# Attention with x transposed by the host, value products of eight heads in one bank, and row-maximum transfers issued ahead of the stack loads

### Which function is being tuned?

```python
def _L0_attn_ref(x, w_qkv, w_out):
    qkv = jnp.einsum('bse,ef->bsf', x, w_qkv)
    qkv = qkv.reshape(b, s, 3, H, D).transpose(2, 0, 3, 1, 4)
    q, k, v = (qkv[0], qkv[1], qkv[2])
    scores = jnp.einsum('bhsd,bhtd->bhst', q, k) * scale
    attn = jax.nn.softmax(scores, axis=-1)
    out = jnp.einsum('bhst,bhtd->bhsd', attn, v)
    out = out.transpose(0, 2, 1, 3).reshape(b, s, e)
    return jnp.einsum('bse,ef->bsf', out, w_out)
...
x = _layernorm(x + _L0_attn_ref(x, L0_attn_w_qkv, L0_attn_w_out), axis=-1)
```

### What does the change do?

The host passes x transposed as well, and the kernel loads xT directly, without x_stage, the transposes (task `xT`) and ScalarE's copy. In the value products two heads share a weight tile of 32 columns: one head fills columns 0 to 8 (values and the column of ones), the other columns 9 to 17, and the rest is zero. All eight units of a half of the heads accumulate into the one bank, so that a batch has two raw copies, two transposes of raw outputs (`norm0`, `norm1`) and two reciprocals in place of four; each normalisation now has two multiplies, and the value copy on ScalarE is in two parts. The table `AT` has nine tasks in place of twelve. On the SyncE queue the transfers of the next batch's first maxima (`rows`) now stand ahead of the first stack load. The start waits for each weight by itself.

```diff
@@ -121,13 +123,15 @@
...
-    AT = {"xT": 1, "norm3": 2, "outT": 3, "max1": 4, "q": 6, "proj": 7, "k": 8, "norm0": 9, "v": 10,
-          "norm1": 11, "max0": 12, "norm2": 14}
+    AT = {"norm1": 2, "outT": 3, "max1": 4, "q": 6, "proj": 7, "k": 9, "norm0": 10, "max0": 12, "v": 14}
     STATS = AT["proj"] + 4
...
-    RAW_AFTER = {0: 0, 1: AT["norm3"] + 1, 2: AT["norm0"] + 1, 3: 0}
-    PRO = 8
+    PRO = 6
+    PER_BATCH = len(AT)
+
+    def by_half(b):
+        return v_ones[b][:, :, :, :].rearrange("p t (q s j) w -> p (t q) s j w", s=2, j=GROUP)
...
@@ -203,9 +206,9 @@
...
     def _(sp):
-        sp.dma_start(w_qkv[:, :], wqkv_dram).then_inc(load_w, 16)
-        sp.dma_start(w_out[:, :], wout_dram).then_inc(load_w, 16)
-        sp.dma_start(ident[:, :], ident_dram).then_inc(load_w, 16)
+        sp.dma_start(w_qkv[:, :], wqkv_dram).then_inc(load_qkv, 16)
+        sp.dma_start(ident[:, :], ident_dram).then_inc(load_ident, 16)
+        sp.dma_start(w_out[:, :], wout_dram).then_inc(load_out, 16)
...
@@ -252,12 +255,12 @@
...
                 parts_to_dram(b + 2, c)
-
-                sp.wait_ge(scores_b, TILES_B * b + TILES_B // 2)
-                stack_load(b + 2, c, 0)
             if b < BATCH - 1:
...
             if b < BATCH - 2:
+
+                sp.wait_ge(scores_b, TILES_B * b + TILES_B // 2)
+                stack_load(b + 2, c, 0)
                 sp.wait_ge(scores_b, TILES_B * b + TILES_B)
...
@@ -268,11 +271,16 @@
...
         for b in (0, 1):
-            pool.dma_start(x_stage[b][:, :, :], x_tok[b]).then_inc(load_x[b], 16)
+            pool.dma_start(xT[b][:, :], xT_dram[b]).then_inc(load_x[b], 16)
         nc.gpsimd.memset(w_r[:, :], 0.0).then_inc(w_r_zero, 1)
...
         for b in (0, 1):
-            nc.gpsimd.memset(v_ones[b][:, :, :, :], 1.0).then_inc(v_ones_set, 1)
+            nc.gpsimd.memset(v_ones[b][:, :, :, :], 0.0).then_inc(v_zero_set, 1)
+        for b in (0, 1):
+            pool.wait_ge(v_zero_set, b + 1)
+            for sub in range(2):
+                last = nc.gpsimd.memset(by_half(b)[:, :, sub, :, sub * (D + 1) + D:sub * (D + 1) + D + 1], 1.0)
+            last.then_inc(v_ones_set, 1)
...
@@ -326,7 +334,8 @@
...
-                pool.dma_start(x_stage[c][:, :, :], x_tok[b + 2]).then_inc(load_x[c], 16)
+                pool.wait_ge(misc_wr, 3 if b == 0 else tasks_before(b - 1, AT["v"]) + 1)
+                pool.dma_start(xT[c][:, :], xT_dram[b + 2]).then_inc(load_x[c], 16)
             for qk in (0, 1):
...
@@ -346,17 +355,12 @@
...
                 pe.wait_ge(misc_rd, tasks_before(of, i) + 1)
-            elif place % RING_BANKS == SPARE_BANK:
+            elif (len(RING) * b + place) % RING_BANKS == SPARE_BANK:
                 pe.wait_ge(misc_rd, PRO)
-        def t_xT(b, c, bank):
+        def t_qk(b, c, bank, qk):
             pe.wait_ge(load_x[c], 8 * (b - c) + 16)
-            for t in range(ST):
-                last = nc.tensor.transpose(bank[:, t * P:(t + 1) * P], x_stage[c][:, t, :], ident[:, :])
-            last.then_inc(misc_wr, 1)
-
-        def t_qk(c, bank, qk):
             nc.tensor.matmul(bank, w_qkv[:, qk * E:(qk + 1) * E], xT[c][:, :],
...
@@ -372,11 +376,11 @@
...
-        def t_norm(b, g, bank):
-
-            pe.wait_ge(raw_done, NG * b + g + 1)
+        def t_norm(b, half, bank):
+
+            pe.wait_ge(raw_done, 2 * b + half + 1)
             for t in range(ST):
-                last = nc.tensor.transpose(bank[:, t * P:(t + 1) * P], out_raw[g % 2][:, t * P:(t + 1) * P],
+                last = nc.tensor.transpose(bank[:, t * P:(t + 1) * P], out_raw[half][:, t * P:(t + 1) * P],
                                            ident[:, :])
...
@@ -420,32 +424,31 @@
...
                 pe.wait_ge(mrow_in[u // (UNITS // 2)], 96 * b + 96)
-            nc.tensor.matmul(exp_bank(n), k_tail[c][rows_of(j % 2), 2 * g + j // 2, t * P:(t + 1) * P],
+            nc.tensor.matmul(exp_bank(b, n), k_tail[c][rows_of(j % 2), 2 * g + j // 2, t * P:(t + 1) * P],
                              q_tail[c][rows_of(j % 2), 2 * g + j // 2, :], start=False, stop=True).then_inc(scores_b, 1)
...
             pe.wait_ge(exp_done, TILES_B * b + GROUP * u + GROUP)
-            if t == 0 and (b, g) != (0, 0):
-
-                pe.wait_ge(raw_done, NG * b + g)
+            if u % HALF == 0 and (b, u) != (0, 0):
+
+                pe.wait_ge(raw_done, 2 * b + u // HALF)
             for j in range(GROUP):
                 mm = nc.tensor.matmul(pv_ps[VW * j:VW * (j + 1), :], v_ones[v_slot][:, t, g * GROUP + j, :],
-                                      probs[u % 2][:, j, :], start=(t == 0), stop=(t == ST - 1))
+                                      probs[u % 2][:, j, :], start=(u % HALF == 0), stop=(u % HALF == HALF - 1))
             mm.then_inc(pv_done, 1)
-        pe.wait_ge(load_w, 48)
+        pe.wait_ge(load_qkv, 16)
         for b in (0, 1):
-            n = 4 * b
-            for i, product in enumerate(("xT", "q", "k", "v")[:4 if b == 0 else 3]):
+            n = 3 * b
+            for i, product in enumerate(("q", "k", "v")[:3 if b == 0 else 2]):
                 pe.wait_ge(misc_rd, n + i)
-                if product == "xT":
-                    t_xT(b, b, spare_bank)
-                elif product == "v":
+                if product == "v":
                     t_v(b, spare_bank)
                 else:
-                    t_qk(b, spare_bank, 0 if product == "q" else 1)
+                    t_qk(b, b, spare_bank, 0 if product == "q" else 1)
+        pe.wait_ge(load_ident, 16)
         for pair in range(LEAD // 2):
...
@@ -469,27 +472,27 @@
...
             claim(b, task_place[u])
-            bank = task_bank(u)
-            if task == "xT":
-                t_xT(b + 2, c, bank)
-            elif task == "q":
-                t_qk(c, bank, 0)
+            bank = task_bank(b, u)
+            if task == "q":
+                t_qk(b + 2, c, bank, 0)
             elif task == "k":
-                t_qk(c, bank, 1)
+                t_qk(b + 2, c, bank, 1)
             elif task == "v":
...
                 t_max(b, 1, bank)
-            elif task == "norm3":
-                t_norm(b - 1, 3, bank)
+            elif task == "norm1":
+                t_norm(b - 1, 1, bank)
             elif task == "outT":
...
             elif task == "proj":
+                if b == 1:
+                    pe.wait_ge(load_out, 16)
                 t_proj(bank)
             else:
-                t_norm(b, int(task[-1]), bank)
+                t_norm(b, 0, bank)
...
@@ -553,7 +552,10 @@
...
             act.wait_ge(misc_wr, count + 1)
-            nc.scalar.copy(v_ones[c][:, :, :, 0:D], bank.rearrange("p (t h d) -> p t h d", t=ST, h=H)).then_inc(misc_rd, 1)
+            split = bank.rearrange("p (a s j d) -> p a s j d", s=2, j=GROUP, d=D)
+            for sub in range(2):
+                last = nc.scalar.copy(by_half(c)[:, :, sub, :, sub * (D + 1):sub * (D + 1) + D], split[:, :, sub, :, :])
+            last.then_inc(misc_rd, 1)
...
@@ -573,32 +575,29 @@
...
-        def e_raw(b, g, count):
-            act.wait_ge(pv_done, 16 * b + 4 * g + 4)
+        def e_raw(b, half, count):
+            act.wait_ge(pv_done, UNITS * b + HALF * half + HALF)
             act.wait_ge(misc_wr, count)
-            nc.scalar.copy(out_raw[g % 2][:, :], pv_ps[:, :]).then_inc(raw_done, 1)
+            nc.scalar.copy(out_raw[half][:, :], pv_ps[:, :]).then_inc(raw_done, 1)
         for b in (0, 1):
-            n = 4 * b
-            e_xT(b, n, spare_bank)
+            n = 3 * b
             for qk in (0, 1):
...
                     act.wait_ge(parts_out, 32 * PARTS)
-                e_part1(qk, n + 1 + qk, spare_bank)
-                e_whole(b, qk, n + 1 + qk, spare_bank)
+                e_part1(qk, n + qk, spare_bank)
+                e_whole(b, qk, n + qk, spare_bank)
             e_part2(b, 0)
...
                 act.wait_ge(v_ones_set, 2)
-                e_v(b, n + 3, spare_bank)
+                e_v(b, n + 2, spare_bank)
         e_max(0, 0, PRO - 1, spare_bank)
...
         def side_copy(b, c, u, task):
-            count, bank = tasks_before(b, u), task_bank(u)
-            if task == "xT":
-                e_xT(c, count, bank)
-            elif task == "q":
+            count, bank = tasks_before(b, u), task_bank(b, u)
+            if task == "q":
                 e_whole(b + 2, 0, count, bank)
...
@@ -623,13 +622,13 @@
...
                     side_copy(b, c, u, task)
-                if u % ST == 0 and u > 0:
-                    e_raw(b, u // ST - 1, tasks_before(b, RAW_AFTER[u // ST - 1]))
+                if u == HALF:
+                    e_raw(b, 0, tasks_before(b, 0))
                 elif u == 0 and b > 0:
-                    e_raw(b - 1, NG - 1, tasks_before(b, RAW_AFTER[NG - 1]))
+                    e_raw(b - 1, 1, tasks_before(b, 0))
         batches(body)
-        e_raw(BATCH - 1, NG - 1, end)
+        e_raw(BATCH - 1, 1, end)
...
@@ -663,17 +662,20 @@
...
         def by_head(bank):
```

(70 more changed lines are left out.)

### What does the profiler show before the change?

One profiled execution on the slowest core, in us unless ns is written; L12 is line 12 of the kernel. 1 busy time (PEld: TensorE's weight loads), 2 busy tenths in 40 slices (PEclk: granted clock), 3 DMA queues, 4 the chain that ended last, 5 costly groups with the idle time before them and its releaser, 6 DMA issues. The chain is left out here.

```text
span 1076.9 us, 19194 instructions
## 1 busy us (share of the span) xinstructions
PE 999.5 (93%) x7032; PEld 387.3 (36%) x7032; DVE 850.3 (79%) x1860; ACT 736.3 (68%) x1406; POOL 307.8 (29%) x310
## 2 busy tenths in 40 slices
PE   4799999999999999999999999999999877599994
PEld 1123333332333233233333233333322445477773
DVE  3798888989898988989898989889894679612176
ACT  2057878787887878787778878787878653043446
POOL 4102132130303031230303031321001003776588
PEclk9999999999999999999999999999999999789997
DMA  3824354526244343536253443535100454222255
GB/s 129 224 60 144 56 147 96 143 75 134 97 102 133 67 136 75 154 77 153 89 110 115 84 135 66 146 91 136 16 12 2 127 176 166 70 42 28 22 157 156
DMA packets 103213, 111.76 MB, mean 104 GB/s; under 512 B 14160, under 2 KB 88144, under 8 KB 103120
## 3 DMA queue, kind: packets, MB, share of 16 engines
q1 hardware_dynamic: 98128, 103.64, 36.3%
q0 software_dynamic: 4992, 6.90, 3.5%
HBM read 57.61 MB, written 52.10 MB: 102 GB/s over the span
## 5 line engine op out<-in xcount | busy, mean ns | idle before, releaser
L646 DVE TENSOR_REDUCE neg_max<-max_ps 128x1 f32<-128x512 f32 x1024 | 657.0, 679 | 102.4 <-PE max_ps L405 99.6
L531 ACT ACTIVATE probs<-ring_ps 128x512 f32<-128x512 f32 x1024 | 545.9, 601 | 140.6 <-PE ring_ps L423 140.4
L405 PE MATMUL max_ps<-k_main,q_main 64*128 64x512 bf16 x1024 | 387.9, 393 | 12.4 <-DMA k_tail<-qk_rows 6.0
L423 PE MATMUL ring_ps<-q_tail,k_tail 64*128 64x512 bf16 x1024 | 316.3, 379 | 1.0 <-DMA q_tail<-max_part 0.9
L413 PE MATMUL ring_ps<-q_main,k_main 64*128 64x512 bf16 x1024 | 312.1, 382 | 1.5 <-ACT probs L531 0.6
L434 PE MATMUL pv_ps<-probs,v_ones 128*32 128x512 f32 x2048 | 272.8, 605 | 0.8 <-ACT probs L531 0.8
L413 PEld LDWEIGHTS ring_ps<-q_main,k_main 64*128 64x128 bf16 x1024 | 67.5, 94 | 273.9 <-ACT probs L531 231.0
L405 PEld LDWEIGHTS max_ps<-k_main,q_main 64*128 64x128 bf16 x1024 | 95.9, 94 | 123.6 <-DVE neg_max L646 70.5
L291 POOL CAST part<-whole 128x512 bf16<-128x512 f32 x28 | 17.0, 606 | 370.2 <-ACT whole L547 370.2
L423 PEld LDWEIGHTS ring_ps<-q_tail,k_tail 64*128 64x128 bf16 x1024 | 95.4, 95 | 11.6 <-DMA q_tail<-max_part 2.1
L303 POOL TENSOR_TENSOR rstd<-moments,attn_minus_half 128x4 f32<-128x4 f32 x15 | 15.5, 1033 | 208.3 <-DVE moments L698 208.3
(11 more groups left out here) (176 smaller groups left out, 900.9 us busy)
## 6 DMA issues: line engine op xcount, KB each, us to landing
qk_rows<-part SPq DMA_DIRECT2D x96, 384.0 KB, 3.3
q_main<-qk_rows SPq DMA_DIRECT2D x64, 256.0 KB
k_main<-qk_rows SPq DMA_DIRECT2D x64, 256.0 KB
x_rows<-z SPq DMA_DIRECT2D x16, 272.0 KB, 3.3
x_stage<-in_L_attn_x POOLq DMA_DIRECT2D x16, 256.0 KB, 3.5
z<-in_L_attn_x SPq DMA_DIRECT2D x16, 256.0 KB, 5.6
sum_rows<-z SPq DMA_DIRECT2D x16, 256.0 KB, 4.3
z<-sum_rows SPq DMA_DIRECT2D x16, 256.0 KB, 5.1
```

The lines of the kernel that those rows point to most:

```text
L405: nc.tensor.matmul(max_ps[:, n % BANKS, :], q_main[c][rows, pair, t * P:(t + 1) * P], k_main[c][rows, pair, :], start=True, stop=True).the ...
L423: nc.tensor.matmul(exp_bank(n), k_tail[c][rows_of(j % 2), 2 * g + j // 2, t * P:(t + 1) * P], q_tail[c][rows_of(j % 2), 2 * g + j // 2, :] ...
L531: nc.scalar.activation(probs[u % 2][:, j, :], exp_bank(n), ACT.Exp, scale=SCALE).then_inc(exp_done, 1)
L646: nc.vector.tensor_reduce(neg_max[pair // HP][:, parity_of(slot), pair % HP, t:t + 1], max_ps[:, n % BANKS, :], AX.X, ALU.max, negate=True ...
```

### How fast was the old version?

| | |
|---|---|
| time, median of 3 runs | 1078.39 us (1078.21 to 1079.88) |
| time of the profiled execution | 1078.82 us |
| its span | 1076.9 us |
| busy share of the span: TensorE (PE) | 93% |
| VectorE (DVE) | 79% |
| ScalarE (ACT) | 68% |
| GpSimd (POOL) | 29% |
| mean granted TensorE clock | 0.981 |

### What was predicted before the run?

The prediction took TensorE to set the pace in the attention phase, with VectorE close behind. Its terms, -27 + 4 - 2 = -25 us, gave about 1053 us, range 1045 to 1061.

### What happened to the run time?

The edit saved 2.2% of the run time.

The changed kernel takes 1054.62 us (median of 4 runs, 1052.49 to 1056.10), against 1078.30 us for the kernel before beside it: a ratio of 0.9778, 95% interval 0.9756 to 0.9799, or 23.7 us less. The profiled execution took 1053.93 us, its span is 1052.1 us, 24.8 us less than the span before. Almost all of that lies between the first exponential of ScalarE and its last: 64.7 to 839.5 us before, 64.1 to 814.6 after, 24.3 us less. In these two profiles the start gives 0.6 us, and the experts behind take as long as before (237.4 and 237.5 us).

What follows compares the result with a forecast made beforehand.

Steps and rivals of the forecast that it cites:

- A task of TensorE costs 0.59 us, and 46 tasks go: 27 us.: Attention phase: dropping x transposes of 14 batches and two raw-output tasks in each of 16 batches saves 27 us.
- VectorE keeps 0.2 to 0.3 us a batch back, 4 us in all.: Attention, statistics unit and normalisation: VectorE, not TensorE, ends the statistics unit, so some 4 us of the saving stays behind.
- 0.27 us for one statistic: Attention, unit with the statistics: four statistics at 0.27 us each add 1.08 us to VectorE's work.
- The 0.27 us that it gave the second multiply of a normalisation: Attention, unit with the other raw-output task: the second multiply per normalisation adds about 0.27 us.
- The start gives 2 us.: Kernel start: x is ready without the transposes and the copy, which saves 2 us.
- The queue is not last, so the order of its transfers is worth nothing.: Queue in attention: the earlier row-maximum transfers lie on a queue that is not last; no term in the sum.
- The strongest counter-case: Unit 4 of the next batch: stack load lands 3 us late in 14 batches, 42 us, 1095 us; chance slower 0.04.

### Why was the prediction right?

The forecast was 1053 us, and 1054.6 were measured. The main cause is that TensorE ended nearly every unit, and that the change takes three side tasks out of a batch, each of which lengthened its unit from 2.50 to 3.09 us; of these 1.77 us a batch VectorE keeps about 0.29 back, and an undisturbed batch fell from 48.93 to 47.43 us. One smaller term, the start, was probably too large, and one step, that the order on the queue is worth nothing, was wrong without moving the sum.

**A task of TensorE costs 0.59 us, and 46 tasks go: 27 us.** Right. The unit that transposed x takes 2.49 us without it. With the x transposes alone put back, a batch takes 0.60 us more and the kernel 11.6 us more, 8.5 of them within the attention's batches; with the four-head banks and their old unit table alone put back, the kernel takes 13.2 us more. It is the task of TensorE that counts and not the time of the copy on ScalarE that belonged to it, although that copy is 0.59 us long too: with three more copies a batch on ScalarE the kernel took 1054.4 us, no more than the changed one.

**VectorE keeps 0.2 to 0.3 us a batch back, 4 us in all.** The cause is right and the size came out at 0.29 us a batch, in part by luck, for the forecast gave no working from its rows to that figure. It doesn't show in the unit of the statistics, 11, as the forecast had it: unit 11 takes 2.50 us, and the backlog comes out in unit 12 (3.51 us, against 2.74 for unit 4 with the same kind of task) and in unit 13. VectorE works without a gap from unit 10 to unit 13, and the score products that it reduces go into three banks, so TensorE can run ahead for a while before it waits. The forecast also missed that the kernel before already lost 0.62 us a batch in these two units; in the changed kernel it is 0.91. It took 0.27 us for one statistic, the length of its record; behind a maximum one takes only 0.20 us. The 0.27 us that it gave the second multiply of a normalisation does not show in unit 10, which takes 3.09 us as such a unit did before; the multiply lies in the same stretch without gaps, and its share of the backlog is not separated. That VectorE is the cause is shown by moving the statistics alone: to unit 9 in the changed kernel this takes off 11.3 us, to unit 10 in the kernel before 9.3 us.

**The start gives 2 us.** Probably too large: 0.6 us in the pair of profiles. The q product did begin 1.73 us earlier, but the first score product waits for the last stack load, and that landed only 0.63 us earlier. In the four profiles with this start unchanged the first score product runs at 31.9 to 33.1 us, in the kernel before at 33.7 (33.3 with its statistics moved), so the start gives about 1 us on the average.

**The queue is not last, so the order of its transfers is worth nothing.** Wrong. With the first stack load alone put back ahead of the row-maximum transfers the kernel takes 8.7 us more (1062.8 us), and TensorE waits at the first tail product of a batch for the row maxima, by up to 2.5 us; behind the longest wait its granted clock was 0.50, and a unit of 2.50 us took 3.97. That the sum did not suffer is luck: the change happens to include the new order, and with the old one the same reasoning would have missed its range, which ended at 1061 us. The changed kernel needs the new order more than the one before. With k in unit 9 in place of 8, ScalarE's copy of the k product comes 27.3 us after the first exponential of the batch in place of 25.4, and the batch is 1.5 us shorter, so that 20.2 us are left until the next batch in place of 23.6. The load waits for the parts that are made from this copy, and the row transfers would stand behind it. In the kernel before these transfers were issued from 448.48 to 452.19 us for a unit 0 at about 455.2 us, and TensorE waited for them at its tail products for only 0.3 us in all from 100 to 700 us. So the new order alone could give little there, though no run tried it.

**The strongest counter-case**, that the stack load lands a unit too late behind the row transfers and costs 42 us, did not occur: in the changed kernel units 3 to 5 of the next batch are not longer than before (3.09, 2.73 and 2.50 us).

On the transposes the Trainium skill, "TensorE: Matmul & The Clock Gate", section "Part 4: PE-mode transpose", gives about 275 ns for one of 128x128 in the context of a kernel (its figure for one alone is for bfloat16). The trace has 287 ns for one in float32 in the mean, but four of them lengthen a unit by 0.59 us only: back to back they overlap, so the price of a task is read from the unit, not from the sum of its records.

The gains of the parts do not add up: 11.6 and 13.2 and 8.7 us are 33.5, and all together gave 23.7. The difference of 9.8 us is near the 8.7 of the order, which by the traces has little to give until the rest of the change has taken the room away.

### What carries over to other kernels?

Where engines run in lockstep in units, take the price of a task from the difference between two units that have it and lack it, not from the length of its records or from busy shares. After taking work from one engine, look for the unit in which the next engine now has a full load: here the fixed work of VectorE, moved into a unit that TensorE makes long anyway, was worth another 11.3 us (1044.3 us in place of 1054.6). On a queue that works in order, a small transfer that the next step waits for belongs ahead of a bulk load that nobody wants yet.

### What was not expected of the hardware?

Transfers of 4 KB that land 1.8 us after their issue in the median took 3.2 us (2.0 to 4.9) when eight loads of the same queue stood directly ahead of them. A wait of TensorE of 2.53 us cost 1.5 us more than its length: behind it the granted clock was 0.50 (543.5 to 546.0 us), and a unit took 3.97 us in place of 2.50. VectorE's short instructions cost less between maxima than their records are long: a statistic of 0.28 us adds 0.20, an aggregation of 0.17 adds 0.09.
